# Random features with the next pair's keys beside this pair's queries, the switch lists by a product, and 14 scatters moved

**Profiler page.** How to read it: one execution, slowest core, us unless ns; L and a number is a source line. 1 busy time by engine, 2 the same in 40 slices (tenths; PEclk the granted TensorE clock), 3 DMA queues, 4 the chain that set the end, 5 groups by cost and what they waited for, 6 DMA issues and landing times. The chain is left out here.

```text
span 2974.8 us, 40092 instructions
## 1 busy us (share of the span) xinstructions
PE 2654.2 (89%) x12633; PEld 1400.8 (47%) x12633; DVE 1746.1 (59%) x2675; ACT 1393.8 (47%) x3277; POOL 1540.3 (52%) x1471
## 2 busy tenths in 40 slices
PE   1699998599999999999999979999995899999956
PEld 1543333344444444444444448533332338678633
DVE  7212234599999989999989966134444523044512
ACT  1112221488888888888888841023332201255310
POOL 4777774677777777777777701257772000000033
PEclk9799999799999999999999988999997899999958
DMA  4421011777777777777777734198896200000454
GB/s 127 134 62 34 25 32 52 239 257 251 266 243 269 248 260 264 251 262 254 255 258 255 254 90 153 31 383 319 321 327 189 77 0 1 0 1 1 142 179 147
DMA packets 195560, 514.01 MB, mean 173 GB/s; under 512 B 49905, under 2 KB 72845, under 8 KB 195453
## 3 DMA queue, kind: packets, MB, share of 16 engines
q0 software_dynamic: 116176, 334.46, 34.4%
q1 hardware_dynamic: 79277, 178.15, 17.3%
HBM read 544.06 MB, written 46.97 MB: 199 GB/s over the span
## 5 line engine op out<-in xcount | busy, mean ns | idle before, releaser
L827 POOL DMA_INDIRECT edge_at_d<-table_d,edge_ids x360 | 468.3, 1301 | 166.5 <-issue 92.6
L835 POOL DMA_INDIRECT edge_at_s<-table_s,edge_ids x360 | 369.3, 1026 | 137.7 <-issue 129.7
L1005 ACT ACTIVATE edge_scaled<-edge_at_s,edge_rec 128x256 f32<-128x256 f32 x1080 | 440.1, 493 | 0.0
L918 PE MATMUL edge_sums<-edge_msg,edge_spread 128*125 128x512 f32 x720 | 387.5, 620 | 4.3 <-DVE edge_msg L1128 4.3
L688 POOL DMA_INDIRECT records<-records_rec,records_slot x323 | 324.7, 1005 | 108.3 <-issue 95.0
L2668 POOL MEMSET switch_none<- 16x128 f32 x1 | 0.2, 194 | 569.1 <-POOLq L1588 569.1
L919 PE MATMUL edge_sums<-edge_scaled,edge_spread 128*125 128x384 f32 x720 | 292.4, 488 | 0.0
L1096 DVE TENSOR_TENSOR edge_ww<-edge_wb,edge_wa_sb 128x1024 f32<-128x1024 f32 x180 | 219.6, 1220 | 33.9 <-ACT edge_wa_sb L992 33.7
L888 PE MATMUL edge_wa<-edge_out_w,edge_hidden 32*128 32x512 f32 x720 | 204.5, 641 | 17.6 <-DVE edge_ww L1096 13.3
L919 PEld LDWEIGHTS edge_sums<-edge_scaled,edge_spread 128*125 128x125 f32 x720 | 135.7, 188 | 174.9 <-issue 174.9
L892 PE MATMUL edge_wb<-edge_out_w,edge_hidden 32*128 32x512 f32 x720 | 204.5, 644 | 0.0
(11 more groups left out here) (422 smaller groups left out, 5169.0 us busy)
## 6 DMA issues: line engine op xcount, KB each, us to landing
experts_mat<-in_L_ffn_w_dram SPq DMA_DIRECT2D x54, 1024.0 KB, 8.8
ffn_mat<-in_L_ffn_w_dram SPq DMA_DIRECT2D x42, 1024.0 KB, 8.4
sw_switch<-in_L_ffn_expert_w_dram SPq DMA_DIRECT2D x16, 1024.0 KB, 9.6
edge_rec<-records SPq DMA_DIRECT2D x90, 80.0 KB
records_rec<-in_edges_dram POOLq DMA_DIRECT2D x9, 660.0 KB, 4.3
edge_at_d<-table_d,edge_ids POOLq DMA_INDIRECT x360
edge_at_s<-table_s,edge_ids POOLq DMA_INDIRECT x360
records<-records_rec,records_slot POOLq DMA_INDIRECT x323
```

The source lines that it names most:

```text
L827: pool.indirect_dma_start(out=at_d[:, rd, j, :], out_offset=None, in_=table_d, in_offset=bass.IndirectOffsetOnAxis(ap=ids[:, rr, j, 0:1], ...
L835: pool.indirect_dma_start(out=at_s[:, rs, j, :], out_offset=None, in_=table_s, in_offset=bass.IndirectOffsetOnAxis(ap=ids[:, rr, j, 1:2], ...
L918: pe.matmul(sums[0:P, :], spread[:, c % 2, j, :], msg[:, c % 2, j, :], start=(j == 0), stop=False)
L1005: done = act.activation(scaled[:, c % 2, j, m, :, :], units[:, 1 + m:5:3 - m, :], ACT.Copy, scale=rec[:, c % RINGR, j, 33 + m:34 + m])
```

**Old kernel.**

| | before |
|---|---|
| time, median of 3 runs | 2968.62 us (2964.15 to 2970.09) |
| profiled execution, time and span | 2976.58 us, 2974.8 us |
| granted TensorE clock over the span | 0.95 |
| PE busy | 2654.2 us (89%) |
| VectorE, ScalarE, GpSimd busy | 1746.1, 1393.8, 1540.3 us |
| scatters of edge records (L688) | 323, mean 1005 ns |
| VectorE, two operands of 128x1536 f32 (L1073) | mean 1753 ns |
| mixer | 139.6 to 513.3 us; GpSimd's last scatter starts at 484.0 us |
| random features, keys and queries | from 2601.5 us; PE busy 19.96 to 20.00 us of each 20 us from 2620 to 2780 us |
| switch routing | 2843.1 to 2873.3 us |

**Computes.**

```python
# L1_mix: random features, 8 heads of 64, proj 266 x 64
def softmax_kernel(data, proj, is_query):
    data_dash = jnp.einsum('bhnd,md->bhnm', data.shape[-1] ** (-0.25) * data, proj)
    diag = (data * data).sum(-1) * 0.5 * data.shape[-1] ** (-0.5)
    stab = jnp.max(data_dash, axis=-1, keepdims=True) if is_query else jnp.max(data_dash)
    return proj.shape[0] ** (-0.5) * (jnp.exp(data_dash - diag[..., None] - stab) + 1e-4)
qp, kp = softmax_kernel(q, proj, True), softmax_kernel(k, proj, False)
d_inv = 1.0 / jnp.einsum('bhnm,bhm->bhn', qp, kp.sum(axis=-2))
context = jnp.einsum('bhnm,bhne->bhme', kp, v)
out = jnp.einsum('bhme,bhnm,bhn->bhne', context, qp, d_inv)
...
# L1_ffn: one of 16 experts for each token, at most int(1.2 * 1250 / 16) = 93 tokens each
routes = jnp.argmax(probs, axis=-1)
pos = jnp.take_along_axis(jnp.cumsum(oh, axis=0), routes[:, None], axis=1)[:, 0] - 1
keep = pos < capacity
buf = jnp.zeros((E, capacity, D), dtype=xf.dtype).at[routes, pos].set(xf)
y = jnp.einsum('ecd,efd->ecf', buf, expert_w) + expert_b[:, None, :]
out = jnp.where(keep[:, None], y[routes, jnp.minimum(pos, capacity - 1)], xf) * route_probs[:, None]
```

**Modification.** Three edits. The scatters of columns 50 to 63 move from the node stage to the mixer. In the random features the queries of a pair alternate, tile by tile, with the keys of the next pair; only the first pair's keys and the last pair's queries run by themselves, and the waits and banks of PSUM follow. The switch lists are made by ten products of a one-hot position (125x128 for each tile) with the token's number at its expert (125x16), summed in PSUM, and the list in memory is gone with its ten scatters and its read.

```diff
-EARLY, NODES_FROM, MIX_FROM = 3, 14, 64
+EARLY, NODES_FROM, MIX_FROM = 3, 14, 50
...
-        units = [(p, q, t) for p in range(PAIRED) for q in (1, 0) for t in range(TILES)]
+        units = [(0, 1, t) for t in range(TILES)]
+        for p in range(PAIRED - 1):
+            for t in range(TILES):
+                units += [(p, 0, t), (p + 1, 1, t)]
+        units += [(PAIRED - 1, 0, t) for t in range(TILES)]
         def query(u):
             return units[u][1] == 0
         def queries_before(u):
             p, q, t = units[u]
-            return p * TILES + (t if q == 0 else 0)
+            return p * TILES + t
         def bank_of(m):
             p, t = divmod(m, TILES)
-            return (p + t + 1) % 2
+            return p % 2 if p < PAIRED - 1 else (p + t + 1) % 2
...
                         pe.wait_ge(diag_set, 1)
-                        if p > 0:
-                            pe.wait_ge(out_kept, p * TILES - 1)
+                        if p >= 2:
+                            pe.wait_ge(out_kept, (p - 1) * TILES)
...
                     pe.wait_ge(ctx_kept, p + 1)
-                    if m >= 2:
-                        pe.wait_ge(out_kept, m - 1)
+                    if m >= 1:
+                        pe.wait_ge(out_kept, m - (bank_of(m) != bank_of(m - 1)))
...
                 for u in range(len(units)):
                     if u + 2 < len(units):
                         dash(u + 2)
-                    if not query(u):
+                    if query(u):
+                        turn(u)
+                    else:
                         gather(u)
-                        if u >= 1 and query(u - 1):
-                            weigh(queries_before(u) - 1)
-                        continue
-                    turn(u)
-                    if query(u - 1):
-                        weigh(queries_before(u) - 1)
+                    if u >= 1 and query(u - 1):
+                        weigh(queries_before(u - 1))
                 weigh(MAXIMA - 1)
...
                 for u, (p, q, t) in enumerate(units):
                     exponentials(u)
-                    if q == 0 and t == 0:
-                        keep_context(p)
+                    if u >= 1 and not query(u - 1) and units[u - 1][2] == TILES - 1:
+                        keep_context(units[u - 1][0])
                     if u >= 1 and query(u - 1):
                         keep_turned(queries_before(u - 1))
...
-                sp.wait_ge(scattered, 16 * TILES)
-                sp.dma_start(listed[:, :], tokens_dram.rearrange("(i p) o -> i (p o)", p=128)).then_inc(listed_in, 16)
 
             @block.gpsimd
             def _(pool):
-                pool.memset(none[:, :], 2.0 ** 20).then_inc(zeroed, 1)
+                pool.iota(token[:, :], pattern=[[P, TILES]], base=1, channel_multiplier=1,
+                          allow_small_or_imprecise_dtypes=True).then_inc(numbered, 1)
                 pool.memset(rows[:, :, :], 0.0).then_inc(zeroed, 1)
-                pool.iota(token[:, :], pattern=[[P, TILES]], base=0, channel_multiplier=1,
-                          allow_small_or_imprecise_dtypes=True).then_inc(numbered, 1)
-                pool.wait_ge(zeroed, 2)
-                pool.wait_ge(numbered, 1)
-                pool.dma_start(tokens_dram.rearrange("(i p) o -> i (p o)", p=128), none[:, :]).then_inc(emptied, 16)
-                pool.wait_ge(emptied, 16)
-                pool.wait_ge(placed, 1)
-                for t in range(TILES):
-                    pool.indirect_dma_start(out=tokens_dram, out_offset=bass.IndirectOffsetOnAxis(
-                        ap=put[:, t:t + 1], axis=0), in_=token[:, t:t + 1], in_offset=None,
-                        bounds_check=SWITCH * 128 - 1, oob_is_err=False).then_inc(scattered, 16)
-                pool.wait_ge(scattered, 16 * TILES)
+                pool.wait_ge(zeroed, 1)
 
             @block.tensor
             def _(pe):
...
                           start=True, stop=False)
                 pe.matmul(rk[0:P, 0:W], k.ones[0:P, 0:P], before[:, :, :].rearrange("p t e -> p (t e)"),
                           start=False, stop=True).then_inc(ranked, 1)
-                pe.wait_ge(listed_in, 16)
-                pe.transpose(rk[:, 256:256 + SWITCH], listed[:, :], k.ident[0:SWITCH, 0:SWITCH]).then_inc(turned, 1)
+                pe.wait_ge(placed, 1)
+                for t in range(TILES):
+                    last = pe.matmul(rk[:, 256:256 + SWITCH], spot[:, t, :], named[:, t, :], start=(t == 0),
+                                     stop=(t == TILES - 1))
+                last.then_inc(listed, 1)
...
                 link(dve.tensor_tensor(rank[:, :, :], rk[0:P, 0:W].rearrange("p (t e) -> p t e", t=TILES), hot[:, :, :],
                                        ALU.mult))
                 link(dve.tensor_reduce(pos[:, :], rank[:, :, :], AX.X, ALU.add))
-                link(dve.tensor_scalar(keep[:, :], pos[:, :], float(SCAP), None, ALU.is_lt))
-                link(dve.scalar_tensor_tensor(place[:, 0, :], best_f[:, :], 128.0, pos[:, :], ALU.mult, ALU.add))
-                link(dve.tensor_scalar(place[:, 1, :], keep[:, :], -float(SWITCH * 128), float(SWITCH * 128), ALU.mult, ALU.add))
-                link(dve.tensor_tensor(place[:, 2, :], place[:, 0, :], place[:, 1, :], ALU.add))
-                dve.tensor_copy(put[:, :], place[:, 2, :]).then_inc(placed, 1)
-                dve.wait_ge(turned, 1)
-                link(dve.tensor_copy(token_rows[:, :], rk[:, 256:256 + SWITCH]))
+                dve.wait_ge(numbered, 1)
+                link(dve.scalar_tensor_tensor(kept[:, :], pos[:, :], float(SCAP), token[:, :], ALU.is_lt, ALU.mult))
+                dve.tensor_tensor(spot[:, :, :], k.iota_f[0:P, :].unsqueeze(1).to_broadcast([P, TILES, 128]),
+                                  pos[:, :].unsqueeze(2).to_broadcast([P, TILES, 128]), ALU.is_equal)
+                dve.tensor_tensor(named[:, :, :], hot[:, :, :], kept[:, :].unsqueeze(2).to_broadcast([P, TILES, SWITCH]),
+                                  ALU.mult).then_inc(placed, 1)
+                dve.wait_ge(listed, 1)
+                link(dve.tensor_scalar(empty[:, 0, :], rk[:, 256:256 + SWITCH], 0.0, 2.0 ** 20, ALU.is_equal, ALU.mult))
+                link(dve.scalar_tensor_tensor(empty[:, 1, :], rk[:, 256:256 + SWITCH], -1.0, empty[:, 0, :],
+                                              ALU.add, ALU.add))
+                link(dve.tensor_copy(token_rows[:, :], empty[:, 1, :]))
...
```

More of the change, by code:

```diff
@@ L2629, in expert_weights, with stage_switch_route @@
     return w["L1_ffn_expert_w"][e].rearrange("(c p) n -> p c n", p=128)
-def stage_switch_route(nc, k, routing, bias_w, share, token_rows, tokens_dram, rows, ahead):
+def stage_switch_route(nc, k, routing, bias_w, share, token_rows, rows, ahead):
     W = TILES * SWITCH
@@ L2637, in stage_switch_route @@
         lg, scored, bias = routing.out[:, 0, :], routing.scored, bias_w.tensors[0]
-        keep = s.sb("keep", [P, TILES])
         logits = s.sb("logits", [P, TILES, SWITCH])
@@ L2647, in stage_switch_route @@
         pos = s.sb("pos", [P, TILES])
-        place = s.sb("place", [P, 3, TILES])
-        put = s.sb("put", [P, TILES], I32)
+        spot = s.sb("spot", [P, TILES, 128])
+        named = s.sb("named", [P, TILES, SWITCH])
+        kept = s.sb("kept", [P, TILES])
+        empty = s.sb("empty", [128, 2, SWITCH])
         total = s.sb("total", [P, TILES])
         token = s.sb("token", [P, TILES])
-        none = s.sb("none", [SWITCH, 128])
-        listed = s.sb("listed", [SWITCH, 128])
         rk = s.ps("rk", [128, 512])
[L2655 to L2658, removed]
+        chain, counted, ranked, exp_asked, exped, placed, zeroed, listed, numbered = (s.sem(n) for n in (
+            "chain", "counted", "ranked", "exp_asked", "exped", "placed", "zeroed", "listed", "numbered"))
         with nc.Block() as block:
@@ L2895, in program @@
     xn1_dram, xn3_dram = dram("xn1_dram", (N, D)), dram("xn3_dram", (N, D))
-    tokens1, tokens3 = dram("tokens1", (STEPS * 128, 1)), dram("tokens3", (SWITCH * 128, 1))
+    tokens1 = dram("tokens1", (STEPS * 128, 1))
     y1_dram, y3_dram = dram("y1_dram", (2 * N, D)), dram("y3_dram", (N, D))
@@ L2989, in program @@
                                      copies=(xn3_dram, y3_dram), stored=stored3)
-                    stage_switch_route(nc, k, routing, b_gate, share, token_rows, tokens3, xg,
+                    stage_switch_route(nc, k, routing, b_gate, share, token_rows, xg,
                                        lambda sp: w_switch.load(sp, sources[8:AHEAD], 8))
```

**Forecast.** GpSimd, then SyncE, was to end the node stage, and TensorE to bound mixer and random features. Gains of 15.3 and 13.3 us less 4.5 us gave 24 us, from 2968.6 to 2944.5 us; predicted 2944 us, 2935 to 2953 us.

**Effect.** The edit saved 0.8% of the run time.

The changed kernel takes 2950.37 us (median of 5, 2942.03 to 2953.91) against 2968.62 us (median of 5, 2964.15 to 2975.68). The ratio on record is 0.992, 95% interval 0.9903 to 0.9937, which is 18.7 to 28.8 us faster; the two medians by themselves lie 18.3 us apart, a quotient of 0.994, at the small end of that interval. The forecast was 2944 us, 24.5 us faster, with 2935 to 2953 us as range. The profiled execution spans 2943.1 us, 31.7 us less than before, at a granted clock of 0.96. All ratios here are of fast runs; one of the ten executions with the alternation alone took 5399.6 us and is not in them.

The account below looks back on a forecast made before the run.

Parts of the forecast that it names:

- the first gain: Border from node stage to mixer: moving fourteen scatters makes the mixer begin 15.3 us sooner, with nothing given back.
- the loss: Random features: alternating queries and keys costs some 0.15 us of waiting in each of 30 tiles, 4 to 5 us.
- GpSimd ends the node stage and SyncE's stores end it once 14 scatters are gone: Node stage: 17.8 us of scatters fewer, so SyncE's end decides; mixer begins near 124.3 us, 15.3 us sooner.
- the scatters end ahead of the last stores in the mixer and give nothing back: Mixer, bound by TensorE: moved scatters end near 488 us, ahead of last products and stores near 495 us.
- TensorE saves nothing by the alternation: Random features: bound by TensorE with the same products, so reordering saves about nothing.
- it then waits for VectorE, 4.5 us in all: Random features: VectorE's features take 2.03 us, TensorE reaches the keys' product after about 1.9; 0.15 us waiting per tile.
- the switch lists come 13.3 us sooner: Switch routing: comparison 1.5 us, ten products 4.3, three short operations 0.6; lists near 2859.5 us in place of 2872.8.
- The 1.9 us: Random features: predicted time for a query's projection, its transposes and the next projection, before the keys' product.
- the sign: Random features: the alternation was expected to cost time, 4 to 5 us, not to save any.

**Why the prediction was right in its total, and which of its steps missed.**

The kernel went from 2968.62 to 2950.37 us, a ratio of 0.992 (0.9903 to 0.9937). The main cause is two chains that led through GpSimd's indirect transfers and became shorter. By the traces they are worth 13.7 us at the mixer's end and 13.3 us in switch routing; each of the two edits alone made the kernel faster, to 0.995 (0.993 to 0.997) and 0.9959 (0.9945 to 0.9972) of the time before. The prediction had 15.3 us for the moved scatters, 13.3 us for the lists and 4.5 us lost by the alternation, 24 us in all; the traces have 13.7 + 13.3 - 1.1 = 25.9 us. Two of the three terms missed: the first gain was put 1.6 us too high, and the loss 3.4 us too high. That the two pull the total opposite ways is luck.

**That GpSimd ends the node stage and SyncE's stores end it once 14 scatters are gone: right.** The mixer starts at 122.1 us in place of 139.6, just behind SyncE's last store. The forecast was 124.3 us; SyncE itself was through at 121.6 us against 123.9, and 0.8 us of the rest was gained before this stage. GpSimd was out at 121.0 us. With 24 scatters moved in place of 14 it was out at 105.7 us, and the mixer started no sooner, at 122.9 us.

**That the scatters end ahead of the last stores in the mixer and give nothing back: wrong.** This is the step that failed. The forecast had the scatters end near 488 us, ahead of the stores near 495 us. The last one was issued at 489.4 us and done at 490.8 us, as the 273 scatters of the mixer came 1.35 us apart on average against 1.33 before. More important, the forecast stopped at the last scatter. GpSimd leaves a stage only after its transfers have landed, at 492.0 us, and after a drain of 7.08 us, at 499.3 us. SyncE, with the stores confirmed, was done at 494.2 us, so 5.1 us of the earlier start were lost. The drain was in the trace of before too, at the same 7.08 us, but hidden 18 us ahead of the stores. With 24 scatters moved the edge stage started another 11.9 us later at an unchanged mixer start, and SyncE waited 16.2 us for GpSimd. With 10 moved the mixer started 5.2 us later, the stores ended it, and the edge stage started only 0.6 us later. So GpSimd was the bound with 14 moved, and a border at 10 gives the same.

The term still came near its 15.3 us, and in part by luck: the mixer started 2.2 us sooner than forecast, and its work up to SyncE's end was 1.3 us shorter than before (372.1 against 373.4 us), neither of them forecast. So 17.5 + 1.3 - 5.1 = 13.7 us.

**That TensorE saves nothing by the alternation: right. That it then waits for VectorE, 4.5 us in all: wrong; 1.1 us measured, and no such wait.** The forecast had VectorE's features ready 2.03 us after the query's projection starts, and TensorE at the keys' product, which needs them, after about 1.9 us. The first number held to 0.01 us (2641.51 to 2643.55). The second was the mis-sized one: projection, transposes and the next projection took 0.65 + 0.81 + 0.64 = 2.10 us, and the features had just come. The 1.9 us leave about 0.60 us for the transposes. In the trace of before that is the time from their start to the next load of weights, where the query's product follows them; the product itself starts after 0.71 us. Where a projection follows them, at the change from keys to queries, it starts after 0.81 us (2621.19 to 2622.00), as it does in the changed kernel. Taken from that row, the sum leaves no wait. What is left is a tile of 4.50 us against 1.74 + 2.71 us, for 30 tiles 1.5 us by this sum and 1.1 us from end to end. So the sign was right for another reason than the one given. The alternation alone measured 1.0014 (0.9999 to 1.0029) of the time before, which does not separate 1.1 from 4.5 us; the traces of seven kernels do (321.1 or 321.2 us with it, 320.0 or 320.1 us without).

**That the switch lists come 13.3 us sooner: right.** Forecast and measured: the comparison of 1,280 elements 1.5 and 1.49 us, the ten products 4.3 and 4.45 us, the three short operations behind them 0.6 and 0.59 us, routing as a whole 13.3 and 13.3 us shorter (30.1 to 16.9 us). The terms that were given add up to 2859.0 us for the lists, with 0.2 us for each of the four dropped operations, 0.5 us ahead of the stated 2859.5 us; VectorE's multiplication of the one-hot rows by the token numbers, 0.32 us, had no term. Before, the ten scatters went out 1.5 us apart from 2854.4 to 2869.1 us, and the list was back for the transpose at 2872.3 us. That chain stood between the last position and the experts. TensorE did not wait for the experts' weights: in the changed kernel it waited for the fetched rows, 11.9 us against 10.1 us before. From the experts' start to the end it took 99.3 to 102.2 us in four kernels with the product and 99.9 to 102.4 us in three with the scatters.

The profiled executions differ by 31.7 us; the 5.8 us above the three terms came from stages that the change does not touch. Ascribing the whole difference to the change would have been an error.

**What to carry to other kernels.**

When work is moved between stages on an engine that is behind another one, add up its whole line to the stage's border: the issues, the landing and the drain, against the moment at which the engine that ends the stage is through. A drain that is hidden in the profile before is a price of the new order. Move only as much as the other side has room for: here the 11th to 14th scatter brought the edge stage 0.6 us, which is within the noise, and the next ten cost 12 us. And where a list is built through memory only to be turned and read back, one comparison and a few small products can replace it.

TensorE was busy all the time in the random features, and there an order that interleaves two kinds of work was worth nothing by itself. Time a step by what follows it, since the span from one start to the next depends on both.

**What the runs showed of the hardware.**

- **GpSimd's drain at the end of a stage.** It took 7.08 us at the mixer's end in all seven kernels, whether 259 or 283 scatters lay in the stage, although all scatters had been confirmed as landed before it began; after the ten scatters of routing it took 0.96 us, and 0.03 us there once they were gone. SyncE's drain at the mixer's end was 0.01 us. The Trainium skill, "VectorE: DVE Perf Modes", section "The DRAIN you can't avoid", tells of drains of about 12 ns on all engines that come from preamble and postamble. Those named here stand at the end of a stage, and only SyncE's has that length. What the 7.08 us consist of was not tried.
- **The drain is not counted as busy**, and the list of waits names another engine for it (PEq L1248: 5.2 us). Here only the sequencer's events showed who was late.
- **TensorE's clock at the start of the mixer.** In the mixer's first 12 us the granted clock was 0.87 after and 0.77 before, between the levels of 2.4 and 1.2 GHz. TensorE had stood still 2.7 us before that start, and 19.5 us in the kernel before. The shorter stop is not shown to be the reason: with the alternation alone TensorE had stood still 18.9 us, and the clock was 0.85. What goes with the clock is the mixer's length up to SyncE's end: 373.3 and 373.4 us in the two kernels with 0.77, and 372.1 to 372.6 us in the five with 0.83 to 0.87.

The start of the mixer, after (stretch, us, busy time of each engine with its instructions, granted clock, DMA share, GB/s):

```profile
122.00:134.00 12.00, 11.85 (x25) 5.25 (x26) 2.36 (x9) 1.81 (x3) 8.81 (x10) 0.87 0.84 246
```

Before:

```profile
139.60:152.00 12.40, 12.36 (x23) 5.33 (x24) 2.37 (x9) 1.81 (x3) 8.83 (x11) 0.77 0.83 242
```

With the alternation alone:

```profile
138.50:150.50 12.00, 12.00 (x24) 5.26 (x25) 2.37 (x9) 1.79 (x3) 8.45 (x11) 0.85 0.84 244
```
